# A graph layer's edge stage: low parts of the edge features on VectorE, the edge factor on ScalarE, the block additions one pair earlier

## What was changed

The low part `ea_lo` of two pairs goes from GpSimd to VectorE, which makes it at the end of every second step, for pairs three ahead of its own. The factor goes from one operation of VectorE to two of ScalarE, one for each item, with the cutoff as scale, behind a wait for the gate's silu. ScalarE's order in a step becomes gate and factor, silu, then rounding or transposed one-hots. The additions move from the third step, ahead of the one-hots, to the second, behind them.

```diff
             @block.gpsimd
-                def rest_of_edges(half, g):
-                    group_done(pool, ea_rounded, half, g)
-                    pool.sem_inc(gate_pool, 1)
-                    two = slice(2 * g, 2 * g + 2)
-                    pool.tensor_tensor(ea_lo[:, two, :], ea_in[:, two, :], ea_hi[:, two, :].bitcast(F32),
-                                       ALU.subtract).then_inc(ea_split[g], 1)
...
-                        if p % 2 == 0:
-                            rest_of_edges(half, p // 2)
...
             @block.scalar
                         done(act, logit_made, at)
                         act.sem_inc(gate_act, 1)
+                        if p == 0:
+                            act.wait_ge(meta_landed[h], landed(h, half))
+                            act.sem_inc(gate_act, 1)
                         act.activation(gated[:, p % 3, :], logit[:, p % 3, :], ACT.Silu).then_inc(logit_silu[p % 3], 1)
+                        done(act, logit_silu, at)
+                        act.sem_inc(gate_act, 1)
+                        done(act, onehot_made, before(h, half, p, 3))
+                        act.sem_inc(gate_act, 1)
+                        for k in range(2):
+                            ins = act.activation(factor[:, p % 3, k:k + 1], gated[:, p % 3, k:k + 1], ACT.Copy,
+                                                 scale=meta_in[:, h, 1, 2 * p + k:2 * p + k + 1])
+                        ins.then_inc(factor_made[p % 3], 1)
 
                 def half_step(h, half):
                     for p in range(PAIRS):
+                        attention(before(h, half, p, 4))
+                        silu(before(h, half, p, 2))
                         if p % 2 == 0:
                             round_edges(half, p // 2)
                         else:
                             one_hots_t(half, p // 2)
-                        silu(before(h, half, p, 2))
-                        attention(before(h, half, p, 3))
...
             @block.vector
-                def factors(at):
-                    h, half, p = at
-                    if exists(half):
-                        if p == 0:
-                            dve.wait_ge(meta_landed[h], landed(h, half))
-                        done(dve, logit_silu, at)
-                        dve.tensor_tensor(factor[:, p % 3, :], gated[:, p % 3, :], meta_in[:, h, 1, 2 * p:2 * p + 2],
-                                          ALU.mult).then_inc(factor_made[p % 3], 1)
+                def rest_of_edges(half, g):
+                    group_done(dve, ea_rounded, half, g)
+                    two = slice(2 * g, 2 * g + 2)
+                    dve.tensor_tensor(ea_lo[:, two, :], ea_in[:, two, :], ea_hi[:, two, :].bitcast(F32),
+                                      ALU.subtract).then_inc(ea_split[g], 1)
...
-                def half_step(h, half):
-                    for p in range(PAIRS):
+                AHEAD = 3
+
+                def steps(h, half, pairs, following):
+                    for p in pairs:
                         products(h, half, p)
-                        factors(before(h, half, p, 1))
-                        add(before(h, half, p, SUM_LAG))
                         one_hots(before(h, half, p, 1))
+                        add(before(h, half, p, SUM_LAG - 1))
                         logits(h, half, p)
+                        if p % 2:
+                            if p + AHEAD < PAIRS:
+                                rest_of_edges(half, (p + AHEAD) // 2)
+                            elif following:
+                                rest_of_edges(half + 1, (p + AHEAD - PAIRS) // 2)
```

More of the change, by code:

```diff
@@ L1101, in half_step @@
                             one_hots_t(half, p // 2)
-                        silu(before(h, half, p, 2))
-                        attention(before(h, half, p, 3))
                 def drain(h, half):
[L1106 to L1109, removed]
+                    for lag in (4, 3, 2, 1):
+                        attention(before(h, half, 0, lag))
+                        if lag > 2:
+                            silu(before(h, half, 0, lag - 2))
                 half_steps(act, half_step, drain)
@@ L1256, in add @@
                                               ALU.add).then_inc(added, 1)
-                def half_step(h, half):
-                    for p in range(PAIRS):
+                AHEAD = 3
+                def steps(h, half, pairs, following):
+                    for p in pairs:
                         products(h, half, p)
-                        factors(before(h, half, p, 1))
-                        add(before(h, half, p, SUM_LAG))
                         one_hots(before(h, half, p, 1))
+                        add(before(h, half, p, SUM_LAG - 1))
                         logits(h, half, p)
[L1266 to L1272, removed]
+                        if p % 2:
[3 more added lines that the diff above has]
+                                rest_of_edges(half + 1, (p + AHEAD - PAIRS) // 2)
+                early, late = range(PAIRS - AHEAD), range(PAIRS - AHEAD, PAIRS)
+                for g in range((AHEAD + 1) // 2):
+                    rest_of_edges(0, g)
+                steps(0, 0, early, True)
+                steps(0, 0, late, True)
+                steps(1, 1, early, True)
+                more = dve.value_load(n_run[0:1, 0:1], min_val=1, max_val=MAX_IT - 1)
+                with dve.Fori(0, more) as i:
+                    steps(1, 2 * i + 1, late, True)
+                    steps(0, 2 * i + 2, early, True)
+                    steps(0, 2 * i + 2, late, True)
+                    steps(1, 2 * i + 3, early, True)
+                end = 2 * more + 2
+                steps(1, 2 * more + 1, late, False)
+                one_hots(before(0, end, 0, 1))
+                add(before(0, end, 0, 1))
         q_room.close()
```

## The computation

```python
q, k, v = (x_norm @ W.T + b for W, b in ((Wq, bq), (Wk, bk), (Wv, bv)))
dk = silu(edge_attr @ Wdk.T + bdk)          # 100000 x 256
dv = silu(edge_attr @ Wdv.T + bdv)
attn = sum(q[dst] * k[src] * dk, axis=1)
attn = silu(attn) * cosine_cutoff(edge_weight)
msg = v[src] * dv * attn[:, None]
agg = segment_sum(msg, dst, num_segments=6250)
```

## Baseline

| | before |
|---|---|
| measured, median of 3 | 2397.27 us |
| profiled execution, own time | 2392.14 us |
| its span | 2390.4 us |
| TensorE, VectorE, ScalarE, GpSimd busy in the span | 2100.4, 1857.6, 1384.5, 1444.9 us |
| the same from 600 to 1000 us (edge stage) | 383.12, 383.56, 284.14, 314.32 us |
| granted TensorE clock from 300 to 1400 us | 1.00 |
| logit reduction on VectorE, one of two per pair | 414 ns |
| low part on GpSimd, one per two pairs | 748 ns |

### Its profile

How to read it: one execution, slowest core, us unless ns; L and a number is a source line. 1 busy time by engine, 2 the same in 40 slices (tenths; PEclk the granted TensorE clock), 3 DMA queues, 4 the chain that set the end, 5 groups by cost and what they waited for, 6 DMA issues and landing times. The chain is left out here.

```text
span 2390.4 us, 57771 instructions
## 1 busy us (share of the span) xinstructions
PE 2100.4 (88%) x13709; PEld 1664.7 (70%) x13710; DVE 1857.6 (78%) x5305; ACT 1384.5 (58%) x2593; POOL 1444.9 (60%) x1488
## 2 busy tenths in 40 slices
PE   3785799999999999999999999676199999999998
PEld 1674566666666666666666666575199999999998
DVE  7576799999999999999999999576256656656654
ACT  0344676777767777767777776266244444444443
POOL 0454777777777777777777777256624435434422
PEclk6898899999999999999999999887599999999999
DMA  4554777777777778777887777553333233233222
GB/s 132 106 163 113 212 227 227 228 231 228 227 230 226 233 224 234 222 230 229 229 230 223 234 226 214 175 179 130 138 54 74 43 80 73 39 81 78 38 43 44
DMA packets 282769, 391.30 MB, mean 164 GB/s; under 512 B 74486, under 2 KB 212230, under 8 KB 282592
## 3 DMA queue, kind: packets, MB, share of 16 engines
q0 software_dynamic: 93216, 267.31, 39.9%
q1 hardware_dynamic: 182448, 117.02, 17.8%
q10 hardware_dynamic: 7056, 6.43, 1.0%
HBM read 333.89 MB, written 57.74 MB: 164 GB/s over the span
## 5 line engine op out<-in xcount | busy, mean ns | idle before, releaser
L1046 POOL DMA_INDIRECT kv_in<-kv_table,src_i x864 | 820.5, 950 | 273.3 <-issue 205.8
L1208 DVE TENSOR_TENSOR kv_in<-kv_in,dkv 128x1024 f32<-128x1024 f32 x432 | 525.8, 1217 | 23.0 <-ACT dkv L1087 20.1
L1087 ACT ACTIVATE dkv<-dkv 128x1024 f32<-128x1024 f32 x432 | 435.2, 1007 | 82.6 <-PE dkv L1125 67.1
L1165 PE MATMUL agg_ps<-kv_in,onehot 128*128 128x256 f32 x1728 | 450.1, 383 | 1.1 <-DVE onehot L1226 1.1
L1875 POOL DMA_INDIRECT out_x<-weighed,row_i x106 | 164.5, 1552 | 404.0 <-DVEq L2057 373.8
L1983 ACT ACTIVATE h_ps<-h_ps,b_cols 128x256 f32<-128x256 f32 x424 | 171.3, 446 | 302.6 <-PE h_ps L1935 302.5
L1236 DVE CUSTOM_DVE_ANT_0 kv_in<-kv_in,q_ps 128x256 f32<-128x256 f32 x864 | 326.3, 414 | 24.9 <-PE q_ps L1150 21.5
L1165 PEld LDWEIGHTS agg_ps<-kv_in,onehot 128*128 128x128 f32 x1728 | 295.0, 189 | 34.9 <-issue 1.9
L1226 DVE TENSOR_SCALAR onehot<-iota_free,meta_in,factor 128x128 f32<-128x128 f32 x864 | 270.3, 371 | 16.5
L1149 PEld LDWEIGHTS q_ps<-q_hi,onehot_t 128*128 128x128 f32 x864 | 162.1, 188 | 161.4 <-issue 161.4
L1149 PE MATMUL q_ps<-q_hi,onehot_t 128*128 x864 | 268.7, 333 | 3.1 <-issue 2.9
(11 more groups left out here) (315 smaller groups left out, 4601.8 us busy)
## 6 DMA issues: line engine op xcount, KB each, us to landing
rel_in<-rel_rows SPq DMA_DIRECT2D x216, 128.0 KB
ea_in<-in_edge_attr_t SPq DMA_DIRECT2D x864, 32.0 KB
xs<-slot_x SPq DMA_DIRECT2D x55, 272.0 KB
kv_in<-kv_table,src_i POOLq DMA_INDIRECT x864, 3.5
kv_table<-kv_out SPq DMA_DIRECT2D x49, 256.0 KB
w_raw<-in_w POOLq DMA_DIRECT2D x12, 1024.0 KB
agg<-in_x SPq DMA_DIRECT2D x7, 896.0 KB, 10.8
res_table<-agg ACTq DMA_DIRECT2D x49, 128.0 KB
```

Of the source, the lines that this page charges most:

```text
L1046: pool.indirect_dma_start(kv_in[:, u, :], None, kv_table, bass.IndirectOffsetOnAxis(ap=src_i[:, h, u:u + 1], axis=0)) \
L1087: act.activation(dkv[:, p % 3, :, :], dkv[:, p % 3, :, :], ACT.Silu).then_inc(dkv_silu[p % 3], 1)
L1165: mm = pe.matmul(agg_ps[:, ds(slot, D)], onehot[:, p % 3, k, :], kv_in[:, 2 * p + k, D:2 * D], start=False, stop=(p == PAIRS - 1 and k == 1))
L1208: dve.tensor_tensor(kv, kv, dkv[:, p % 3, :, :], ALU.mult).then_inc(kv_made[p % 3], 1)
```

## Forecast, written ahead of the run

TensorE was taken to set the edge stage's pace, VectorE tied closely to it; 0.25 us by 72 groups of six pairs, 18 us, plus a few for less disturbed VectorE, gave about 2377 us, between 2345 and 2414.

## On the chip

The edit cost 1.1% of the run time.

| | before | after |
|---|---|---|
| measured, median | 2396.45 us (4 runs) | 2423.24 us (4 runs; 2420.43 to 2425.11) |
| ratio, 95% interval | | 1.0111 (1.0094 to 1.0129) |
| profiled span | 2390.4 us | 2420.9 us |

The account below looks back on a forecast made before the run.

Parts of the forecast that it names:

- The old wait goes: TensorE's blanking of the sum bank: its wait for VectorE's two additions, 0.73 us each, should go with the additions one pair earlier.
- A smaller wait replaces it, 0.45 us: TensorE's query product waits for logits now behind the additions: about 0.45 us of stall comes back.
- the 0.28 us that old and new wait were to leave: TensorE, edge stage: old wait gone less new stall, near 0.3 us won per six pairs.
- VectorE's relief of 0.5 us per six pairs: VectorE: factor goes, 1.6 us per six pairs; three low parts come, 1.1 us; gives slack rather than time.
- ScalarE's delays, 0.05 us per six pairs: ScalarE gains about 0.4 us per pair, to some 2.6 us in 2.65; 0.05 us per six pairs taken back.
- The strongest way to slower: ScalarE reaches rounding and factor late, VectorE waits and drags TensorE: 0.3 us per six pairs, about 2419 us; slower overall 0.25.

## Looking back

### Why the prediction was wrong

The forecast was 2377 us, 18 us and a little more to be won; it came out at 2423.24 us, 26.8 us slower. The main cause is the place of the additions inside VectorE's step, between the one-hots and the logits. With low parts and factor on VectorE that place alone takes the kernel from 2387.24 to 2414.48 us, and with the additions in the same step but behind the logits it takes 2368.47 us. The second cause is the factor on ScalarE: with the additions in their old place it takes the kernel from 2387.24 to 2409.28 us.

In what follows TensorE's work is cut into steps of one pair, six to a half; a sum bank is blanked in the fourth.

- **The old wait goes: right.** TensorE's wait of the blanking for the additions, 0.73 us per six pairs, is in no row of the changed kernel.
- **A smaller wait replaces it, 0.45 us: this step failed. The mechanism was right, the size was wrong.** Measured, TensorE idles 1.09 us per six pairs ahead of the query product (60.1 us in 55 waits), and 1.00 us with the factor back on VectorE, so it isn't ScalarE's doing. The term counted 0.74 us of additions and 0.8 us of logits "with their handovers" against 1.13 us of edge products. The line measured with VectorE ready and waiting was 2.12 us: 0.45 us from the end of the sums to the first addition, 0.67 us to the first logit, 0.76 us of logits, 0.24 us to the query product. The two ways across from one engine to the other, 0.7 us together (with some register work of the program in the first), had been given next to nothing. In the changed kernel the same line took 2.32 and 2.13 us by turns. So the 0.28 us that old and new wait were to leave was not there. With low parts and factor on VectorE the move takes the fourth step from 3.89 to 3.96 us.
- **A term that the forecast put at nothing: TensorE's sixth step.** It takes 2.99 us in the changed kernel in place of 2.66 us, 0.33 us of the 0.38 us that the change costs per six pairs. With the factor back on VectorE it is 2.90 us, with the additions back in the third step 2.66 us, so it comes with the additions in the second step. It is long in every second half alone (3.24 us, against 2.75 us in the others), where TensorE's loop over two halves comes round in the program. VectorE's logits come just in time then and no longer early. It fits that the turn of the loop was hidden while TensorE's program ran ahead of its matmuls and shows once it has to wait for the logits; no run takes the turn away, so this stays open.
- **VectorE's relief of 0.5 us per six pairs: the net was right, by luck, and its use was not what was forecast.** Its busy time fell from 383.56 to 363.65 of 400 us, 0.5 us of a period. The terms were off: of the factor's 270 ns, 0.12 us was standing behind GpSimd's low part, since the same operation takes 151 ns once that is off GpSimd, and a low part on VectorE takes 426 ns rather than 370. What was freed came back as waits: 0.92 us per six pairs for the factor and 0.57 us for the sums and the block number.
- **ScalarE's delays, 0.05 us per six pairs: wrong, 0.31 us.** That is the 22.0 us between the kernels with low parts on VectorE and additions in the old place, by 72. The forecast compared ScalarE's load with the length of a pair, and its "some 2.6 us" is not even the sum of its rows: 284.14 of 400 us is 2.05 us in a mean pair of 2.89 us, and 0.4 us more is 2.45. What counts is the time from the logits to the factor. The gate, its handover and the two factor operations are 0.88 us where the factor on VectorE was 0.15 us, and they start behind whatever ScalarE has begun, such as the transposed one-hots. The Trainium skill, Perfetto Trace Analysis, section "Optimizing Scalar/DVE Operations", says that moving work to ScalarE may make sense when VectorE is saturated. This case shows where it doesn't: VectorE was busy 390.04 of 400 us, yet giving its factor away cost 22.0 us, as its next operation needs the result.
- **The strongest way to slower was named, and it is the smaller part.** It was ScalarE late with factor and rounding, at 0.3 us per six pairs and 2419 us; all that is slower had a chance of 0.25. The factor's part came true: 22.0 us with the additions in their old place, but only 8.8 us where they stand ahead of the logits, since VectorE waits for the sums there anyway. VectorE's wait for the rounding did not: ahead of its low parts it idles 0.0 us in the changed kernel. Its price of 0.3 us is near the 0.31 us measured with the additions in their old place. That its time is near the measured one is luck: without this cause the changed kernel would still be at 2414.48 us.

By parts: low parts on VectorE, with ScalarE's new order, give 9.2 us (2396.45 to 2387.24), the additions ahead of the logits take 27.2 us, the factor on ScalarE takes another 8.8 us; together 26.8 us.

### What to carry to other kernels

When an operation is moved on an engine that works in order, look at what stands behind it in that step: it now waits for everything that the moved operation waits for, and if another engine waits for that, the line goes through all of them. Add such a line up from starts in the timeline, with the ways from one engine to the other; here they were 0.7 us of 2.12 us, more than the 0.28 us that was to be won, and placing the same additions one operation later, with low parts and factor on VectorE, took 46.0 us off (2414.48 to 2368.47). Look too at the steps behind the one that changes: here most of the loss, 0.33 us of 0.38 us, stood two steps further on. An operation of 0.15 us whose result is needed at once is worth keeping where its reader is.

### What the runs showed of the hardware

A two-operand subtraction on GpSimd (0.75 us) and some VectorE operations on SBUF don't overlap freely. The same factor took 270 ns with it about and 151 ns without, and two one-hots took 1.61 us and not 0.60 us where they met it. Which VectorE operation is hit depends on the phase between the engines: moving two additions of 0.74 us in all, with nothing else changed and the low parts on GpSimd, cost 121 us, where the same move with the low parts on VectorE cost 27.2 us.

An idle of TensorE can cost more than the profile books for it. With low parts and factor on VectorE, TensorE's step with the blanking took 3.89 us where the blanking waited for the additions, and 2.89 us with the additions in the second step behind the logits, where nothing in it waited: 1.00 us, of which 0.64 us (36.4 us in 57 waits) is booked as idle.
